# Landmark stage and attention over landmarks rewritten in a hybrid attention and expert kernel

## The diff under test

All Fori loops of `landmarks` and `attend`, and the outer one of VectorE in `pinv_apply`, are unrolled. In `landmarks` the masked copies shrink from 8 to 2: a pair of heads now uses 32 rows of TensorE. Landmarks come from the mean of h, projected as 64 more columns, and no longer from q and k. GpSimd normalises attn2 and prepares the residual; the column sums are a product with two columns; copies are dropped. y is kept with zeros and a one beside each head (17 columns, two halves), so that `attend` gets the sums of the exponentials from the product with the values and divides afterwards. In `attend` the scores have a single buffer of four banks; VectorE shifts three of its four pairs, ScalarE the last by its bias. The expert weights are loaded in `experts`. The core of the diff:

```diff
 def landmarks(nc, a, keep):
...
-        qlx = [sb(f"qlx{i}", [P, LH, LM]) for i in range(2)]
+        qlx = [sb(f"qlx{i}", [P, 2, LM]) for i in range(2)]
...
         @block.tensor
+            def sims(n):
+                pe.wait_ge(s["qlx_done"], n + 1)
+                pe.wait_ge(s["k_done"], n + 1)
+                at_least(pe, s["pair_done"], LP * n)
+                for j in range(LP):
+                    r = slice(32 * j, 32 * j + 32)
+                    m = pe.matmul(sim_ps[:, j, 0:LKEYS], qlx[n % 2][r, :, :].rearrange("p h m -> p (h m)"), kc[n % 2][r, :],
+                                  start=True, stop=True)
+                m.then_inc(s["sim_ready"], 1)
...
+            def project_k(n):
+                pe.wait_ge(s["hmean_done"], n + 1)
+                at_least(pe, s["qlx_done"], n)
+                at_least(pe, s["col_done"], n - 2)
+                pe.matmul(qk_ps[:, 0:LKEYS], w[:, P:2 * P], hT[n % 2][:, :], start=True, stop=True)
+                pe.matmul(qk_ps[:, LKEYS:LKEYS + LM], w[:, 0:P], hT[n % 2][:, TOK:LKEYS], start=True, stop=True).then_inc(s["k_ready"], 1)
...
+            for n in TICKS:
+                if live(n - 1):
+                    sims(n - 1)
+                if live(n):
+                    transpose_h(n)
+                if live(n - 2):
+                    transpose_p3(n - 2, 0)
+                if live(n - 3):
+                    transpose_y(n - 3)
+                if live(n - 2):
+                    transpose_p3(n - 2, 1)
+                if live(n - 2):
+                    column_sums(n - 2)
                 if live(n):
+                    project_k(n)
+                    project_q(n)
+                if live(n - 2):
+                    values(n - 2)
                 if live(n):
+                    project_v(n)
...
         @block.vector
+            def mean_h(n):
+                dve.wait_ge(s["hT_done"], n + 1)
+                at_least(dve, s["hmean_done"], n)
+                dve.tensor_reduce(hsum[:, :], hT[n % 2][:, 0:TOK].rearrange("p (m l) -> p m l", l=4), X, ALU.add).then_inc(s["hsum_ready"], 1)
+                dve.wait_ge(s["hsum_ready"], n + 1)
+                dve.tensor_scalar(hT[n % 2][:, TOK:LKEYS], hsum[:, :], 0.25, None, ALU.mult).then_inc(s["hmean_done"], 1)
...
+            for n in TICKS:
+                if live(n - 2):
+                    reciprocals(n - 2)
+                if live(n - 3):
+                    scale_y(n - 3)
+                if live(n - 1):
+                    maxima(n - 1)
                 if live(n):
+                    mean_h(n)
+                if live(n - 2):
+                    row_sums(n - 2)
+                if live(n) and live(n + 1):
+                    norm(n + 1)
+                if live(n):
+                    spread_ql(n)
...
         @block.scalar
+            for n in TICKS:
                 if live(n):
+                    copy_h(n)
+                if live(n - 2):
+                    copy_p3(n - 2, 0)
+                    copy_p3(n - 2, 1)
                 if live(n):
+                    copy_k(n)
+                    copy_q(n)
+                if live(n - 1):
+                    exp(n - 1)
...
 def attend(nc, a, keep):
...
         @block.tensor
+            def sims(n):
+                pe.wait_ge(s[f"q_loaded{n % 3}"], 16 * (n // 3 + 1))
+                pe.wait_ge(s["klx_done"], n + 1)
+                at_least(pe, s["shifted"], n)
+                at_least(pe, s["last_pair_read"], n)
+                for c in range(2):
+                    for j in range(LP):
+                        r = slice(32 * j, 32 * j + 32)
+                        m = pe.matmul(sim_ps[:, j, P * c:P * c + P], qT[n % 3][r, P * c:P * c + P],
+                                      klx[n % 2][r, :, :].rearrange("p h m -> p (h m)"), start=True, stop=True)
+                m.then_inc(s["sim_ready"], 1)
...
+            def values(n):
+                at_least(pe, s["scaled"], n)
+                for g in range(2):
+                    pe.wait_ge(s["pT_done"], 2 * n + g + 1)
+                    for j in range(2 * g, 2 * g + 2):
+                        for c in range(2):
+                            at = LP * WID * c + WID * j
+                            m = pe.matmul(o_ps[:, at:at + WID], pT[:, j, P * c:P * c + P], z_all[:, (n * LP + j) * WID:(n * LP + j + 1) * WID],
+                                          start=True, stop=True)
+                m.then_inc(s["o_ready"], 1)
...
         @block.vector
+            def shift(n):
+                dve.wait_ge(s["sim_ready"], n + 1)
...
+                dve.tensor_reduce(nmx[n % 2][:, :, :], sims, X, ALU.max, negate=True).then_inc(s["max_ready"], 1)
...
+                dve.tensor_tensor(e[n % 3][:, 0:3, :, :], sims[:, 0:3], nmx[n % 2][:, 0:3, :].unsqueeze(3).to_broadcast([P, 3, 4, LM]),
+                                  ALU.add).then_inc(s["shifted"], 1)
...
         @block.scalar
+            def exp(n):
+                act.wait_ge(s["shifted"], n + 1)
+                act.activation(e[n % 3][:, 0:3, :, :], e[n % 3][:, 0:3, :, :], ACT.Exp).then_inc(s["exp_done"], 1)
+            def exp_last_pair(n):
+                act.wait_ge(s["max_ready"], n + 1)
+                at_least(act, s["pT_ready"], 2 * (n - 2))
+                for h in range(4):
+                    m = act.activation(e[n % 3][:, 3, h, :], sim_ps[:, 3, LM * h:LM * h + LM], ACT.Exp, bias=nmx[n % 2][:, 3, h:h + 1])
+                m.then_inc(s["last_pair_read"], 1)
+            for n in TICKS:
+                if live(n - 2):
+                    copy_p(n - 2)
+                if live(n - 3):
+                    copy_o(n - 3)
+                if live(n - 1):
+                    exp(n - 1)
                 if live(n):
+                    exp_last_pair(n)
```

More of the change, by code:

```diff
@@ L623, in landmarks @@
         s = Sems(nc, ctx, "lm")
-        ident, t, mean, rr, r1 = (keep[k] for k in ("ident", "t", "mean", "rr", "r1"))
+        ident, t, mean, rr, r1, nmr = (keep[k] for k in ("ident", "t", "mean", "rr", "r1", "nmr"))
         v_all, a_all, y_all, kl_all, q_dram = (keep[k] for k in ("v", "attn2", "y", "kl", "q_dram"))
@@ L642, in landmarks @@
         p3T = sb("p3T", [P, 2, 2, 2, P])
-        at = [sb(f"at{i}", [P, LP, LM]) for i in range(2)]
-        rsum, rmax, cmax = sb("rsum", [P, LP]), sb("rmax", [P, LP]), sb("cmax", [P, LP * LM])
+        rsum, rmax, cmax = sb("rsum", [P, LP]), sb("rmax", [P, LP]), sb("cmax", [P, LP])
         yT = sb("yT", [P, P])
@@ L653, in landmarks, with live, rows, attn2 @@
         block = ctx.enter_context(nc.Block())
[L655 to L672, removed]
+        TICKS = range(IMGS + 3)
+        def live(n):
+            return 0 <= n < IMGS
+        def rows(n, c):
+            return t[:, (2 * n + c) * P:(2 * n + c + 1) * P]
+        def attn2(n):
+            return a_all[:, n * LP * LM:(n + 1) * LP * LM].rearrange("p (j m) -> p j m", j=LP)
+        def vals(n):
+            return v_all[:, n * TOK:(n + 1) * TOK].rearrange("p (c d) -> p c d", c=2)
         @block.sync
@@ L687, in _ @@
                                                             ap=[[1, P], [1, 3 * P]])).then_inc(s["t_loaded"], 16)
+            for n in range(IMGS):
+                sp.wait_ge(s["q_done"], n + 1)
+                sp.dma_start(q_dram[:, n * TOK:(n + 1) * TOK], qs[n % 2][:, :]).then_inc(s[f"q_stored{n % 2}"], 16)
+            for par in range(2):
+                sp.wait_ge(s[f"q_stored{par}"], 16 * (IMGS // 2))
             sp.wait_ge(s["t_loaded"], 16 * (1 + LH))
@@ new lines, in transpose_h, with transpose_p3 @@
+            def transpose_h(n):
+                pe.wait_ge(s["hn_ready"], n + 1)
+                at_least(pe, s["q_done"], n)
+                for c in range(2):
+                    m = pe.transpose(ht_ps[:, P * c:P * c + P], hn[n % 2][:, c, :], ident[:, :])
+                m.then_inc(s["hT_ready"], 1)
+            def transpose_p3(n, g):
+                if g == 0:
+                    pe.wait_ge(s["pair_done"], LP * n + LP)
+                at_least(pe, s["p3T_done"], 2 * n + g)
+                for jj in range(2):
+                    for c in range(2):
+                        m = pe.transpose(pt_ps[:, jj, c, :], p3[n % 2][:, 2 * g + jj, P * c:P * c + P], ident[:, :])
+                m.then_inc(s["p3T_ready"], 1)
@@ new lines, in column_sums @@
+            def column_sums(n):
+                pe.wait_ge(s["at_done"], n + 1)
+                pe.wait_ge(s["qlx_done"], min(n + 2, IMGS))
+                at_least(pe, s["col_done"], n)
+                for jj in range(2):
+                    for q in range(2):
+                        m = pe.matmul(qk_ps[64 * q:64 * q + 64, 384 + 2 * jj:386 + 2 * jj], attn2(n)[:, 2 * jj + q, :], halves[:, :], start=True, stop=True)
+                m.then_inc(s["col_ready"], 1)
+            def project_k(n):
[4 more added lines that the diff above has]
```

(201 more changed lines are left out.)

401 lines of the change are left out of this document (95 added, 306 removed).

## What the kernel has to compute

```python
h = layernorm(x) * ln_w + ln_b
q, k, v = split(h @ w_qkv)                 # 8 heads of 16, q scaled by 16 ** -0.5
q_l, k_l = means of q, k over groups of l = n // 64 tokens
attn1 = softmax(q @ k_l.T); attn2 = softmax(q_l @ k_l.T); attn3 = softmax(q_l @ k.T)
attn2_inv = moore_penrose_iter_pinv(attn2)  # 6 iterations, start divided by
                                            # (largest row sum) * (largest column sum)
out = attn1 @ attn2_inv @ (attn3 @ v) + depthwise_conv(v, w_res)
return x + out @ w_out + b_out
```

## The kernel as it stood

| | |
|---|---|
| time, median of 3 runs | 1675.52 us (1673.1 to 1676.16) |
| the profiled execution: its time, its span | 1673.86 us, 1672.1 us |
| busy of the span: PE, DVE, ACT, POOL | 1301.4, 1074.0, 845.0, 695.3 us |
| `landmarks`: VectorE scales y (two ops of a tick) | 0.45 us |
| VectorE takes maxima over the landmark keys (L798) | 414 ns |
| VectorE reduces q over 4 tokens (L813) | 415 ns |
| TensorE projects q and k (L733, four records) | 1.13 us |
| ScalarE copies q and k out (L869, L871) | 383 ns, 379 ns |
| `attend`: VectorE sums exponentials (L1209), takes maxima (L1218), shifts (L1221) | 1201, 1211, 1224 ns |
| ScalarE exponential of 1024 (L1272), two copies of p (L1266) | 1057 ns, 1.09 us |
| ScalarE copies o (L1269) | 383 ns |

### Its profile

How to read it: one execution, slowest core, us unless ns; L and a number is a source line. 1 busy time by engine, 2 the same in 40 slices (tenths; PEclk the granted TensorE clock), 3 DMA queues, 4 the chain that set the end, 5 groups by cost and what they waited for, 6 DMA issues and landing times. The chain is left out here.

```text
span 1672.1 us, 43121 instructions
## 1 busy us (share of the span) xinstructions
PE 1301.4 (78%) x15550; PEld 1024.8 (61%) x15550; DVE 1074.0 (64%) x2685; ACT 845.0 (51%) x2146; POOL 695.3 (42%) x663
## 2 busy tenths in 40 slices
PE   5988889895788888889999977777506984869970
PEld 2665656664556556479999964444406873859860
DVE  2566766675799999257778769999422553725542
ACT  1455655563566666244654624444405762636640
POOL 2344443442111111035656654444051576674535
PEclk9899998998899999999999989999657986979995
DMA  3000000001000000072000030000012332535532
GB/s 46 20 26 24 25 25 20 26 20 40 25 19 16 16 17 18 1 224 71 4 4 4 4 92 23 22 22 22 20 39 62 103 104 75 146 106 150 137 98 69
DMA packets 144407, 82.96 MB, mean 50 GB/s; under 512 B 38976, under 2 KB 139008, under 8 KB 144256
## 3 DMA queue, kind: packets, MB, share of 16 engines
q1 hardware_dynamic: 118400, 51.42, 11.2%
q0 software_dynamic: 8192, 16.79, 3.5%
q10 hardware_dynamic: 17664, 12.59, 2.4%
HBM read 35.67 MB, written 40.89 MB: 46 GB/s over the span
## 5 line engine op out<-in xcount | busy, mean ns | idle before, releaser
L1088 POOL TENSOR_TENSOR pi_base<-pi_wy,pi_lin 128x320 f32<-128x320 f32 x192 | 159.3, 868 | 139.8 <-ACT pi_lin L1056 139.8
L524 POOL TENSOR_TENSOR wa_sc<-wa_sc,wa_mx 128x1024 f32<-128x1024 f32 x64 | 121.7, 1901 | 203.9 <-DVE wa_mx L339 203.9
L1692 DVE SCALAR_TENSOR_TENSOR moe_act<-moe_g,moe_ws,moe_sil 128x256 f32<-128x256 f32 x184 | 80.5, 479 | 162.3 <-ACT moe_sil L1544 154.4
L1746 POOL DMA_INDIRECT x_sorted<-moe_vn,moe_idx x128 | 124.6, 974 | 130.5 <-DVE moe_idx L1669 92.3
L1754 POOL DMA_INDIRECT moe_gb<-y_sorted,moe_idx x128 | 122.5, 957 | 105.0 <-DMA y_sorted<-moe_yo 48.6
L1489 PE MATMUL moe_y<-moe_ws,moe_act 128*128 128x128 f32 x736 | 101.7, 283 | 50.5 <-DVE moe_yo L1699 50.4
L1489 PEld LDWEIGHTS moe_y<-moe_ws,moe_act 128*128 128x128 f32 x736 | 99.1, 198 | 58.8 <-DVE moe_act L1692 54.1
L1070 DVE SCALAR_TENSOR_TENSOR pi_cub<-pi_ps,pi_wy 128x320 f32<-128x320 f32 x192 | 94.3, 491 | 63.0 <-ACT pi_lin L1056 44.2
L897 POOL TENSOR_TENSOR lm_qlx<-lm_ql,keep_hmask 128x512 f32<-128x512 f32 x32 | 33.3, 1042 | 236.5 <-DVE lm_ql L813 236.5
L1055 ACT ACTIVATE pi_w<-pi_ps 128x256 f32<-128x256 f32 x192 | 88.4, 460 | 82.9 <-PE pi_ps L996 82.9
L333 DVE TENSOR_TENSOR wa_sc<-wa_s,wa_bm 128x512 f32<-128x512 f32 x128 | 82.2, 684 | 53.8 <-PE wa_s L216 53.8
(11 more groups left out here) (221 smaller groups left out, 3297.9 us busy)
## 6 DMA issues: line engine op xcount, KB each, us to landing
x_sorted<-pi_zeros SPq DMA_DIRECT2D x8, 1472.0 KB
moe_xr<-x_sorted SPq DMA_DIRECT2D x92, 128.0 KB
y_sorted<-moe_yo SPq DMA_DIRECT2D x92, 128.0 KB, 1.8
wa_x_in<-in_x ACTq DMA_DIRECT2D x16, 256.0 KB, 2.8
wa_kx<-wa_kT SPq DMA_DIRECT2D x256, 16.0 KB
q_scratch<-lm_qs ACTq DMA_DIRECT2D x32, 128.0 KB, 1.7
at_qT<-q_scratch ACTq DMA_DIRECT2D x32, 128.0 KB
out<-keep_t SPq DMA_DIRECT2D x32, 128.0 KB
```

Source lines behind the costliest of these rows:

```text
L524: pool.tensor_tensor(sc[u][:, :, :], sc[u][:, :, :], mx[u][:, :].unsqueeze(2).to_broadcast([P, HEADS, E]), ALU.subtract).then_inc(s["sub_d ...
L1088: pool.tensor_tensor(base[i][:, :, :], wy[i][:, :, :], lin[i][:, :, :], ALU.subtract).then_inc(s[f"base_done{i}"], 1)
L1746: pool.indirect_dma_start(out=x_sorted[c][:, :], out_offset=bass.IndirectOffsetOnAxis(ap=idx[:, k, CT * c + T:CT * c + T + 1], axis=0), in ...
```

## On the chip

Change in run time: +4.5%.

| | before | after |
|---|---|---|
| time, median | 1674.31 us (1671.17 to 1676.16) | 1749.01 us (1747.65 to 1750.64) |
| ratio after to before, 95% interval | | 1.0449 [1.0429, 1.0468] |
| the profiled execution's span | 1672.1 us | 1746.9 us |
| mean granted clock of TensorE over the span | 0.912 | 0.844 |
| busy DVE, ACT, POOL | 1074.0, 845.0, 695.3 us | 934.3, 866.3, 696.0 us |

The account below looks back on a forecast made before the run. VectorE set the landmark stage's pace before; after, one chain through nearly all of an image. +43 us there, -33 in attention and +10 elsewhere made about 20 us slower: 1696 us, 8 times in 10 between 1668 and 1720.

Parts of the forecast that it names:

- the closed chain of waits: Landmark stage: the new orders make nearly all of an image one chain, about 9.4 us with semaphores.
- the chain's cost in the landmark stage: Landmark stage: about 9.4 us an image against 8.06, a loss of 1.3 us 32 times, 43 us.
- the small costs outside it: Pseudo-inverse copies 5 us, zeroing y ahead of the landmarks 3, later loading of expert weights 2; 10 us in the sum.
- Attention: Attention over landmarks: 5.87 us per image falls to about 4.85, giving back 1.0 us 32 times, 33 us.
- small copies: Pseudo-inverse: it has more small copies, costing 5 us.
- zeroing y: Ahead of the landmarks: zeroing y costs 3 us.
- what ends last: Attention: ScalarE ends last, at about 4.85 us per image, with scores, copies and exponentials.
- the second candidate: Attention: TensorE's sixteen loads for the values keep it close to ScalarE's about 4.85 us.
- The way to the other side: Landmark stage: chain ends at 8.1 us, costing nothing; time about 1652 us; chance of faster by over 0.2% 0.23.

## Afterwards

### Why the prediction was wrong

The kernel was forecast 20 us slower, at 1696 us with a range of 1668 to 1720; it took 1749.01 us, 75 us over before, outside the range. The direction was right, and so was the closed chain of waits that it rested on. A cost was missing from the sum, TensorE's lower clock (40.5 us), and two terms were too small: the chain's cost in the landmark stage (43 us forecast, 56.6 measured) and the small costs outside it (10 us forecast, 15.0 measured). Attention gave back 37.1 us for 33. That makes +75.0 us where +20 were forecast.

**Main cause of the outcome.** The landmark stage took 97.1 us more between its first and last scores (245.1 to 342.2 us), because an image became one closed chain of waits, and because TensorE, idle for parts of that chain, was granted its lower clock for much of the stage. With nothing changed but products without use in TensorE's waits, the granted clock between 440 and 720 us rose from 0.71 to 0.99, the kernel fell from 1749.0 to 1708.3 us, and the stage from 342.2 to 301.7 us: 40.5 us of the 97.1 are the clock. The other 56.6 us are put down to the chain, 9.59 us a tick at the full clock against 7.91 before (31 times 1.68 are 52 us; the remaining 4.5 are in the first two ticks, which had no fill and still ran in part at the lower clock). With the mean of h also put ahead of the scaling of y and the maxima on VectorE, and six products without use in one wait in place of eight in two, the tick was 8.28 us, the stage 260.8 us and the kernel 1669.8 us, 0.3% below before: shortening the chain and holding the clock up undo the kernel's loss. So the new order took 40.9 us out of the stage; the 15.7 us by which it is still longer than before are read as the rest of the chain, which no run took apart, and attention pays for them.

**The chain: right as a mechanism, its cost too small.** The prediction had one image go round a closed chain of waits in 9.4 us a tick, for +43 us in the stage. In the trace each step waits for the one before it: scores 0.82 us, transposes to y, scaling of y 0.46, maxima 1.22 and 0.41, mean of h 0.42 and 0.19, key projection 0.82, copies, exponentials from 571.87 to 574.98 us, 3.11. At full clock the tick is 9.59 us. A small miss is in the copies, 0.77 us from the start of k's to the start of the exponentials for 0.65. As much came from the other side of the difference: the prediction took 8.06 us for a tick of before, which is the longer of two that take turns, 7.68 and 8.06; the mean is 7.91. So the chain cost 1.7 us a tick and not 1.3, and the stage 56.6 us at the full clock and not 43. The scores are 2.95 times as fast as the 2.42 us of before. The Trainium skill's page TensorE: Matmul & The Clock Gate, section Measured speedup vs the span model, has 3.07 times for four products of 512 columns on 32 rows each; with 320 columns this trace agrees in kind.

**The clock: the step that failed.** The prediction's sum for a tick held no term for TensorE's clock: every duration came from, or was estimated from, a stage where the granted clock was 1.00, and was carried to one where TensorE has less to do in a longer tick. There it was 0.59 to 0.83 in stretches of 40 us. At the lower level the scores took 1.45 us for 0.82 and the key projection 1.43 for 0.82, both on the chain, and ticks grew to 12.24 us. The engine did the same steps each tick and waited in between, 1.2 us for the mean of h and 1.4 us for the last exponential. With those two waits filled by products that nobody reads the clock was 0.99 and 40.5 us of the stage went. By the Trainium skill's page TensorE: Matmul & The Clock Gate, section What's actually happening, "the default state is throttled, and activity releases the throttle"; the run with filled waits agrees, 0.71 to 0.99. The fill shortens TensorE's waits and gives it more work at once, so the runs do not tell whether the longer waits or the smaller work of the new stage (scores of 0.82 us for 2.42) let the clock down.

That is also why reordering alone disappointed. With VectorE's maxima put ahead of its scaling of y, and nothing else changed, the kernel took 1725.5 us, with the mean of h first 1731.5 us, with clocks of 0.68 and 0.66: the ticks that met the higher level were 8.57 and 8.28 us, but most did not meet it. The same order with the mean of h first gave 17.5 us with the clock left to itself and 38 us with it held up.

**The pseudo-inverse and the rest: mis-sized.** The prediction gave 5 us to small copies, 3 to zeroing y and 2 to the expert weights. The pseudo-inverse lost 14.0 us between its first and last pi_lin (ScalarE's step in each round): 10.4 us at three group borders, some 3.5 us each, where VectorE now copies y in two halves (0.64 us per image for 0.32) and TensorE waits for the copies that stand behind, and 3.6 us in the rounds, most of it in the first group. Another 3.0 us went between the last landmark scores and the first pi_lin, where the first group's copies took 5.2 us for 2.6. The start of the stage and the experts lost nothing: first scores came 1.7 us earlier, and from the last attention scores to the end it is 501.3 us against 501.6. That the copies in halves are the cause at the borders is read from the timelines and was not tried by itself, and the cause of the 3.6 us in the rounds stays open.

**Attention: near in size, in part by luck, and wrong in what ends last.** It was to give back 33 us at 4.85 us a tick, with ScalarE ending last. It gave back 37.1 us; the tick is 4.50 us, 5.87 before, and TensorE is busy 38.88 of 40 us. At 1.37 us an image that would be 42 us, but the first five ticks took 27.6 us together where five of 4.50 make 22.5: a tick forecast too long and a start that was left out cancelled in part. The four short exponentials for the last pair took 0.94 us together, and the profile shows no wait ahead of the next scores: the exponentials end at 1209.40 us, the projection before those scores at 1209.71, so the two are close and TensorE ends last. The prediction had the second candidate named, the sixteen weight loads for the values; with their products they take 1.94 us a tick.

**The way to the other side** was a landmark tick of 8.1 us and a time of 1652 us. A tick of 8.28 us exists, but only with another order of VectorE's steps and the clock held up, and the kernel then took 1669.8 us.

### What to carry to other kernels

When a stage is rewritten to take load off its busiest engine, write down the order of every engine's list and follow one image round until it meets itself: the closed chain, not the new load, sets the tick, and here putting one 0.6 us step (the mean of h) ahead of two others was worth 1.3 us of every tick once the clock was held up (9.59 to 8.28 us). Then ask what the engine with a clock that moves will be doing: if it has less to do or waits more than before, its durations from the old stage may no longer hold, and a cure for the chain may pay little until the clock is looked after. In an experiment on an order, print the granted clock of the stage beside the time.

### What the runs showed that was not expected

Adding 240 products, each read by nobody, to a stage that was not short of work made the kernel 40.7 us faster (1749.0 to 1708.3 us). A shorter chain did not bring the clock of the stage back: it was 0.71 in the new kernel and 0.68 and 0.66 with the two shorter orders, in one traced execution of each, though TensorE's busy time rose from 200.31 to 215.38 and 217.55 of 280 us; part of that rise is the same work at the lower level. And with the waits filled TensorE was busy 216.78 of 280 us, no more than the 217.55 us with the mean of h first and no fill, at a clock of 0.99 instead of 0.66: the busy share of a stretch does not tell at which level it ran.
